# First loads, normalisation and queries inside the first context attention; experts' gathers, sums and normalisation inside the second

### Which function is being tuned?

```python
def _L0_xattn_ref(values, keys, queries, Wv, Wk, Wq, Wo, bo):
    v = (values @ Wv.T).reshape(N, -1, H, D)
    k = (keys @ Wk.T).reshape(N, -1, H, D)
    q = (queries @ Wq.T).reshape(N, -1, H, D)
    energy = jnp.einsum('nqhd,nkhd->nhqk', q, k)
    attn = jax.nn.softmax(energy / jnp.sqrt(jnp.float32(E)), axis=3)
    out = jnp.einsum('nhql,nlhd->nqhd', attn, v).reshape(N, -1, H * D)
    return out @ Wo.T + bo
...
def _moe_ffn(x, wr, w1, b1, w2, b2):
...
    y = (jnp.einsum('ecf,efd->ecd', h, w2) + b2[:, None, :]) * (1.0 - MOE_TOKEN_DROPOUT)
    y1 = y[top1, jnp.minimum(s1, C - 1)]
    y2 = y[top2, jnp.minimum(s2, C - 1)]
    return g1[:, None] * y1 + g2[:, None] * y2
...
def _L1_xattn_ref(x, cond_k, cond_v, w_proj, b_proj):
    q = x.reshape(B, T, H, d) * scale
    k = cond_k.reshape(B, S, H, d) * scale
    v = cond_v.reshape(B, S, H, d)
    scores = jnp.einsum('bthd,bshd->bhts', q, k)
    w = jax.nn.softmax(scores.astype(jnp.float32), axis=-1).astype(scores.dtype)
    out = jnp.einsum('bhts,bshd->bthd', w, v).reshape(B, T, W)
    return out @ w_proj.T + b_proj
...
x = x + _L0_xattn_ref(ctx, ctx, _layernorm(x), ...)
x = x + _L0_attn_ref(_layernorm(x), ...)
x = x + _L0_ffn_ref(_layernorm(x), ...)        # self attention, then x + moe
x = x + _L1_xattn_ref(_layernorm(x), ctx, ctx, ...)
x = x + _L1_attn_ref(_layernorm(x), ...)
x = x + _L1_ffn_ref(_layernorm(x), ...)
```

### Which lines change?

The loads, the normalisation and the query projection go into the block of the first attention. Each load has a semaphore of its own; context block 0 and two weights are issued by ScalarE, the rest by SyncE. Tiles are turned and projected two at a time: the first pair ahead of the scores, the others within batches 1, 5 and 9. The output bias is broadcast at load and added to X by GpSimd, in place of a matmul. In the expert block the gathers and sums go; they are in the block of the second context attention, through a ring of eight. The first four tiles are summed and normalised ahead of VectorE's first maximum, tiles 4 to 7 are summed in batches 1 and 2 and scaled in batch 4; the pairs are turned ahead of the scores and in batches 1, 5 and 7. The copies of context values for batches 0 and 1, and the clearing of their tiles, move from GpSimd to VectorE.

```diff
-def context_attention_stage(nc, stage, X, QT, par_q, half, twice, ident, ctxT_d, ctx_d, WkT, WvT, WoT, bo, ones, others=(), others_loaded=None):
+def first_attention_stage(nc, stage, X, eps, xnT, QT, par_q, half, twice, ident, x_d, ctxT_d, WqT, WkT, WvT, WoT, bo, firsts, constants, others, others_loaded):
...
+        def querying(c):
+            return [(("q", c), (query_taken, ONE + c + 1))]
+        uses += projections(0) + turning(0) + projections(1) + querying(0)
         for n in range(B):
...
             for r in range(4):
                 uses.append(((n, r), transposed(n, r)))
                 if r == 1 and n % 2 == 0 and n > 0:
                     uses.append((("out", n // 2 - 1), (x_added, ONE + n // 2)))
+                if r == 1 and n % 4 == 1 and n // 4 + 1 < CH:
+                    uses += turning(n // 4 + 1)
+            if n % 4 == 1 and n // 4 + 1 < CH:
+                uses += querying(n // 4 + 1)
             uses += projections(n + 2)
         uses.append((("out", NT - 1), (x_added, ONE + NT)))
...
+                def load_rows(g):
+                    sp.dma_start(X[:, 2 * g:2 * g + 2, :], x_d.rearrange("(t p) d -> p t d", p=P)[:, 2 * g:2 * g + 2, :]).then_inc(x_in[g], 16)
+                load_rows(0)
+                sp.dma_start(ident[:, :], firsts["ident"]).then_inc(turn_in, 16)
+                load_rows(1)
+                sp.dma_start(*firsts["WqT"]).then_inc(wq_in, 16)
+                load_rows(2)
+                load_rows(3)
+                load_context(1)
+                for dst, src in firsts["rest"]:
+                    sp.dma_start(dst, src).then_inc(rest_in, 16)
                 each = -(-len(others) // (B - NB + 1))
...
-                    sp.wait_ge(*others_loaded)
+                for n in range(2, B):
+                    load_context(n)
+                    for dst, src, sem in others[(n - 2) * each:(n - 1) * each]:
...
                 def queries(t):
+                    pool.wait_ge(query_taken, ONE + t // 2 + 1)
                     if t >= 2:
                         pool.wait_ge(s_mm, ONE + 4 * (2 * t - 2))
                     for e in range(2):
                         nc.gpsimd.tensor_scalar(qpair[t % 2][:, :, :, e, :], QT[:, :, t * P:(t + 1) * P].rearrange("p m (j q) -> p m j q", j=2), par_q[:, e:e + 1], None, ALU.mult).then_inc(q_ready, 1)
...
+                def add_bias(t):
+                    pool.wait_ge(normed.scaled, ONE + t + 1)
+                    nc.gpsimd.tensor_tensor(X[:, t, :], X[:, t, :], bo[:, :], ALU.add).then_inc(bias_added, 1)
...
-                queries(0)
                 for j in range(2):
                     nc.gpsimd.memset(vals[j][:, :, :, :, :], 0.0).then_inc(zeroed, 1)
-                pool.wait_ge(zeroed, ONE + 2)
-                if not projected:
-                    take_values(0)
+                pool.wait_ge(rest_in, ONE + 16 * len(firsts["rest"]))
+                queries(0)
+                queries(1)
                 for n in range(B):
-                    if n % 2 == 0 and n // 2 + 1 < NT:
-                        queries(n // 2 + 1)
-                    if not projected and n + 1 < B:
-                        take_values(n + 1)
+                    if n % 2 == 0:
+                        if 2 <= n // 2 + 1 < NT:
+                            queries(n // 2 + 1)
+                        add_bias(n // 2)
                     spread_out(n)
...
+                def turn(c):
+                    if c == 0:
+                        pe.wait_ge(turn_in, ONE + 16)
+                    acc = work_bank(("turned", c))
+                    pe.wait_ge(normed.scaled, ONE + 2 * c + 2)
+                    for k in range(KD):
+                        for i in range(2):
+                            mm = nc.tensor.transpose(acc[:, (2 * k + i) * P:(2 * k + i + 1) * P], normed.rows[:, 2 * c + i, k * P:(k + 1) * P], ident[:, :])
+                    mm.then_inc(turned, 1)
+                def query(c):
+                    if c == 0:
+                        pe.wait_ge(wq_in, ONE + 16)
+                    acc = work_bank(("q", c))
+                    pe.wait_ge(turned_taken, ONE + c + 1)
+                    for m in range(KD):
+                        for k in range(KD):
+                            mm = nc.tensor.matmul(acc[:, m * 2 * P:(m + 1) * 2 * P], WqT[:, k, m * P:(m + 1) * P], xnT[:, k, c * 2 * P:(c + 1) * 2 * P], start=(k == 0), stop=(k == KD - 1))
+                    mm.then_inc(query_mm, 1)
...
+                    if n == 0:
+                        pe.wait_ge(rest_in, ONE + 16 * len(firsts["rest"]))
                     pe.wait_ge(spread_ready, ONE + n + 1)
...
                     acc = work_bank(("out", t))
                     for k in range(KD):
...
-                        nc.tensor.matmul(acc[:, 0:D], headsT[:, 2 * k:2 * k + 2, :], WoT[:, k, :], start=(k == 0), stop=False)
-                    nc.tensor.matmul(acc[:, 0:D], ones[0:1, :], bo[0:1, :], start=False, stop=True).then_inc(out_mm, 1)
...
-                for n in range(2 if projected else 0):
-                    keys_of(n)
-                    values_of(n)
+                        mm = nc.tensor.matmul(acc[:, 0:D], headsT[:, 2 * k:2 * k + 2, :], WoT[:, k, :], start=(k == 0), stop=(k == KD - 1))
+                    mm.then_inc(out_mm, 1)
+                keys_of(0)
+                values_of(0)
+                turn(0)
+                keys_of(1)
+                values_of(1)
+                query(0)
                 scores(0)
                 for n in range(B):
+                    ahead = n // 4 + 1 if n % 4 == 1 and n // 4 + 1 < CH else None
                     for r in range(4):
                         transposes(n, r)
                         if r == 1 and n % 2 == 0 and n > 0:
                             output(n // 2 - 1)
+                        if r == 1 and ahead is not None:
+                            turn(ahead)
                     if n + 1 < B:
                         scores(n + 1)
-                    if projected and n + 2 < B:
+                    if ahead is not None:
+                        query(ahead)
+                    if n + 2 < B:
...
+                nc.scalar.dma_start(ctxT[0][:, :, :], ctxT_d[0].rearrange("(k p) s -> p k s", p=P)).then_inc(ctx_in[0], 16)
+                nc.scalar.dma_start(*firsts["WkT"]).then_inc(wk_in, 16)
+                nc.scalar.dma_start(*firsts["WvT"]).then_inc(wv_in, 16)
+                act.wait_ge(constant, ONE + 1)
+                for g in range(CH):
+                    normed.roots(act, g)
+                take_keys(0)
+                take_values(0)
+                take_turned(0)
+                take_keys(1)
+                take_values(1)
+                take_query(0)
                 for r in range(4):
                     exps(0, r)
                 for n in range(B):
+                    ahead = n // 4 + 1 if n % 4 == 1 and n // 4 + 1 < CH else None
                     for r in on_act:
                         take_transposed(n, r)
+                    if ahead is not None:
+                        take_turned(ahead)
...
+                    if ahead is not None:
+                        take_query(ahead)
+                    if n + 2 < B:
...
                 def add(t):
                     dve.wait_ge(out_mm, ONE + t + 1)
+                    dve.wait_ge(bias_added, ONE + t + 1)
                     nc.vector.tensor_tensor(X[:, t, :], bank(("out", t))[:, 0:D], X[:, t, :], ALU.add).then_inc(x_added, 1)
+                nc.vector.memset(eps[:, :], EPS).then_inc(constant, 1)
+                for tile, value in constants:
+                    nc.vector.memset(tile, value).then_inc(constant, 1)
+                for g in range(CH):
+                    dve.wait_ge(x_in[g], ONE + 16)
+                    normed.moments(dve, 2 * g)
+                    normed.moments(dve, 2 * g + 1)
+                    if g >= 1:
+                        normed.inverses(dve, g - 1)
+                    normed.variances(dve, g)
+                    if g >= 1:
+                        normed.scale(dve, 2 * g - 2)
+                        normed.scale(dve, 2 * g - 1)
+                normed.inverses(dve, CH - 1)
+                normed.scale(dve, NT - 2)
+                normed.scale(dve, NT - 1)
                 for r in range(4):
                     maxima(0, r)
...
+def plain_context_attention_stage(nc, stage, X, eps, slot, weight, y_d, y_out, QT, par_q, half, twice, ident, ctxT_d, ctx_d, WoT, bo, others=(), others_loaded=None):
...
+    RING = 8
+    TURNED_BESIDE = {1: 1, 5: 2, 7: 3}
...
+        uses = [(("turned", 0), (turned_taken, ONE + 1))]
         for n in range(B):
             for r in range(4):
                 uses.append(((n, r), transposed(n, r)))
                 if r == 1 and n % 2 == 1 and n > 1:
                     uses.append((("out", n // 2 - 1), (x_added, ONE + n // 2)))
+                if r == 1 and n in TURNED_BESIDE:
```

(132 more changed lines are left out.)

107 lines of the change are left out of this document (46 added, 61 removed).

### What does the profiler show before the change?

The page is one execution under the profiler, slowest core; times in us unless marked ns, Lnnn a source line. Parts: engine busy times, 40 slices in busy tenths (PEclk is TensorE's granted clock), DMA queues, the critical chain, the costliest instruction groups (busy, mean ns, idle before and its releaser), DMA issues. The chain is left out here.

```text
span 1019.1 us, 20044 instructions
## 1 busy us (share of the span) xinstructions
PE 844.6 (83%) x7412; PEld 630.0 (62%) x7412; DVE 585.1 (57%) x1368; ACT 429.7 (42%) x1255; POOL 336.4 (33%) x464
## 2 busy tenths in 40 slices
PE   3699999794999999949787199995189996686998
PEld 2577777441899999834455188884167774474344
DVE  2145555556799999873585232331458885473651
ACT  2366566365745542024463000000246662763630
POOL 0212111033799999610140810002344431151000
PEclk9899999797899999976896599998569997898999
DMA  2411530000000000000200236631155210000001
GB/s 87 138 30 39 174 111 2 1 1 1 1 1 1 1 2 1 1 1 0 83 3 8 93 112 197 204 106 57 49 163 178 86 44 1 2 3 1 0 1 42
DMA packets 45142, 51.59 MB, mean 51 GB/s; under 512 B 7190, under 2 KB 40708, under 8 KB 44918
## 3 DMA queue, kind: packets, MB, share of 16 engines
q1 hardware_dynamic: 41318, 44.13, 13.8%
q0 software_dynamic: 1536, 4.08, 1.2%
q10 hardware_dynamic: 2192, 2.10, 0.6%
HBM read 43.07 MB, written 7.34 MB: 49 GB/s over the span
## 5 line engine op out<-in xcount | busy, mean ns | idle before, releaser
L656 POOL TENSOR_TENSOR r_faded<-r_state,rec_f 128x256 f32<-128x256 f32 x128 | 82.3, 643 | 17.7 <-DVE r_state L635 7.8
L683 PE MATMUL r_u_ps<-r_t_in,l_same_head 128*128 128x256 f32 x256 | 87.5, 423 | 0.0
L662 POOL TENSOR_TENSOR r_q_in<-r_state,rec_q 128x256 f32<-128x256 f32 x128 | 82.3, 643 | 0.3 <-DVE r_state L635 0.2
L690 PEld LDWEIGHTS r_o_ps<-l_head_of,r_q_in 128*128 128x128 f32 x512 | 76.9, 191 | 7.0 <-POOL r_q_in L662 0.4
L1231 ACT ACTIVATE a_prob<-a_s_ps,a_negmax 128x256 f32<-128x256 f32 x128 | 59.1, 490 | 37.2 <-DVE a_negmax L1256 37.2
L969 ACT ACTIVATE a_prob<-a_s_ps,a_negmax 128x256 f32<-128x256 f32 x128 | 59.3, 490 | 18.7 <-DVE a_negmax L1003 18.7
L690 PE MATMUL r_o_ps<-l_head_of,r_q_in 128*128 128x8 f32 x512 | 65.2, 236 | 0.3 <-POOL r_q_in L662 0.3
L628 DVE TENSOR_TENSOR r_update<-r_u_ps,rec_k 128x256 f32<-128x256 f32 x128 | 55.2, 432 | 7.1 <-PE r_u_ps L683 7.1
L1741 PE MATMUL m_h_ps<-m_rowsT,l_w 128*128 128x256 f32 x256 | 58.0, 387 | 0.3 <-ACT m_rowsT L1784 0.3
L1003 DVE TENSOR_REDUCE a_negmax<-a_s_ps 128x2 f32<-128x512 f32 x64 | 39.8, 684 | 31.1 <-PE a_s_ps L891 31.1
L635 DVE TENSOR_TENSOR r_state<-r_update,r_faded 128x256 f32<-128x256 f32 x128 | 54.4, 425 | 4.4
(11 more groups left out here) (318 smaller groups left out, 2014.1 us busy)
## 6 DMA issues: line engine op xcount, KB each, us to landing
l_w<-in_B_w SPq DMA_DIRECT2D x16, 1024.0 KB, 6.0
a_ctxT<-in_ctxT SPq DMA_DIRECT2D x32, 256.0 KB, 2.8
a_ctx<-in_ctx SPq DMA_DIRECT2D x16, 256.0 KB, 4.5
expert_rows<-ffn_zeros SPq DMA_DIRECT2D x8, 256.0 KB, 3.1
m_rows<-expert_rows SPq DMA_DIRECT2D x8, 256.0 KB, 5.9
expert_out<-m_y ACTq DMA_DIRECT2D x7, 256.0 KB, 6.7
all_X<-in_x SPq DMA_DIRECT2D x4, 256.0 KB
l_b<-in_B_b SPq DMA_DIRECT2D x1, 1024.0 KB
```

The lines of the kernel that those rows point to most:

```text
L656: nc.gpsimd.tensor_tensor(faded[m][:, :, :], state[(t + 1) % 2][m][:, :, :], row("f", t, m), ALU.mult).then_inc(faded_ready[m], 1)
L662: nc.gpsimd.tensor_tensor(q_in[t % 2][m][:, :, :], state[t % 2][m][:, :, :], row("q", t, m), ALU.mult).then_inc(q_ready[m], 1)
L683: nc.tensor.matmul(u_ps[t % 2][m][:, 0:B, :], same_head[:, :], t_in[m][:, :, :], start=False, stop=True).then_inc(u_mm[m], 1)
L690: mm = nc.tensor.matmul(o_ps[:, 2 * m + c, :, t % U], q_in[t % 2][m][:, c * (B // 2):(c + 1) * (B // 2), :], head_of[:, :], start=True, st ...
```

### How fast was the old version?

| | |
|---|---|
| median of 3 runs | 1019.51 us (1017.07 to 1020.38) |
| profiled execution, its own time | 1020.91 us |
| span of its profile | 1019.1 us |
| mean granted TensorE clock | 0.896 |
| TensorE busy | 844.6 us (83%) |
| VectorE busy | 585.1 us (57%) |
| ScalarE busy | 429.7 us (42%) |
| GpSimd busy | 336.4 us (33%) |

### Faster or slower?

Run time went down by 2.8%.

The changed kernel took 990.75 us (median of 4 runs, 989.34 to 992.36) against 1019.3 us (median of 4): a ratio of 0.9723, with a 95% interval of 0.9699 to 0.9748. It is 28.5 us faster; 35 were forecast. The time lies in the forecast's range of 973 to 996 us.

What follows compares the result with a forecast made beforehand. TensorE was taken to set the pace inside both context attentions and to idle ahead of each. From 1019.5 us, net 18 us at the first and 17 us at the second came off: 984.5, rounded to 984 us, 80% range 973 to 996.

Steps and rivals of the forecast that it cites:

- First lead-in: Start to first scores of the first attention: keys near 7 us, scores near 22 us, 22 us earlier.
- First loop: First attention's loop: three turns and query projections move in, less eight bias matmuls, 4 us back.
- Second lead-in: First gather to first scores of the second attention: scores need only four gathers and two tiles, 21 to 23 us earlier.
- Second loop: Second attention's loop: remaining gathers, sums, scales and three turns move in; slack takes a part, 5 us charged.
- the case for a slower kernel: Both loops: GpSimd's gathers, VectorE's sums and work-bank waits stretch them over 35 us, ending near 1025 us; chance of slower 0.02.

Runs made afterwards that it cites:

- all three edits in the first order: Changed kernel without roots and sums of tiles 4 to 7, turns in batches 1, 6 and 8, GpSimd's queries not moved: 987.91 us, ratio 0.97.
- the last order: Changed kernel without roots and sums of tiles 4 to 7, turns in batches 1, 6 and 8, queries spread last in batch 6: 981.48 us, ratio 0.9641.

### Why the kernel became faster, and where the prediction was off

**The main cause.** Both context attentions keep TensorE nearly full, and ahead of each it stood mostly idle while loads, gathers and normalisation ran in blocks of their own. The change puts that work inside the attentions and starts TensorE after a small part of it. The first scores now come 20.9 us after the start, not 44.1, and in the second attention 15.5 us after the first gather, not 36.8: 44.5 us gained. Some 16 us are lost again: 1.6 in the first loop, 12.5 in the second, 2.0 in the untouched last stretch, which lay between 171.3 and 174.2 us over ten kernels. That leaves 28.5 us, 1019.3 to 990.75. With the first part alone (loads, first normalisation and queries inside the first attention) the kernel took 999.24 us, and with the second alone (gathers, sums and normalisation inside the second attention) 1010.73 us, against 1017.61: 18.4 and 6.9 us.

**First lead-in: right.** Forecast were keys from about 7 us and first scores near 22 us, 22 us earlier. Measured were 5.9 and 20.9 us, 23.2 us earlier. The same chain of projections set it, and at its end GpSimd's spreading of the queries, for which TensorE stood 2.7 us.

**First loop: charged somewhat too high.** Three turns and query projections less the eight bias matmuls were to cost 4 us; the loop grew by 1.6 us, from 145.2 to 146.8. Over the eight kernels with this part it took 146.8 to 148.4 us, and in the two without it 145.2 and 143.8, so the cost lies between 1.6 and 4.6 us. Its turns stand in batches where no output projection takes a bank, and all its roots are taken ahead of the first exponential.

**Second lead-in: right in size, in part by luck.** Forecast were 21 to 23 us, measured 21.3. The path to the scores was the one named: four gathers, two tiles, the turn, the queries. But the forecast had the first scores 13.4 us after the first gather and then 2 us in which VectorE's work on four tiles held the first maximum. In the trace the scores themselves came 2.2 us later than that, at 15.5 us, as GpSimd stood 3.8 us behind its eighth gather for the turned tiles; VectorE was done by then and stood 1.3 us for the scores.

**Second loop: the step that failed.** The prediction charged 5 us for the sums, scales and turns that move into this loop, on the ground that VectorE's slack takes a part. The loop grew by 12.5 us, from 107.3 to 119.8. VectorE's sums were real but only 3.3 us of it: with the sums of tiles 4 to 7 left out, the steps (the time from one batch's reciprocal to the next) from batch 1 to 3 went back from 8.7 and 7.7 to 6.1 and 7.0 us. Two further causes had no term in the charge; the second of them, the ring of banks, was named only in the case for a slower kernel:

- ScalarE takes the roots for tiles 4 to 7 between exponentials, and loads another function table before and after. From the first table load to the next exponential it was 3.1 us, 2.6 us of it the two loads; TensorE stood 1.5 us, and the granted clock then fell to 0.50 for about 3.5 us. The step from batch 4 to 5 took 10.5 us, not 7.0. In the kernel before the roots stood in a block with no exponentials. With the turns already moved (next point) this step took 10.1 us, and with the roots and sums left out as well 7.0 us again; by subtraction the roots are 3.0 us of the loop (116.2 less 109.9 less the 3.3 of the sums). With the roots alone left out the loop fell by 2.7 us.
- The turns of the third and fourth pair stand in batches whose output projection also takes one of three work banks of PSUM. The batch's last transpose then waits for the add that frees the output's bank, and the add comes behind two maxima of the next batch: 1.1 us each time, and behind the second of these waits a second fall of the clock. With those turns one batch later, and GpSimd's queries of one batch moved behind its factors, the loop fell by 3.6 us to 116.2 us.

The three together were nearly all: with roots and sums of tiles 4 to 7 left out and the turns and queries moved, the loop took 109.9 us and the kernel 981.48 us. GpSimd still issued the gathers in that loop, so this can cost no more than the 2.6 us that it takes above the 107.3 us of before. Of these 2.6 us, 0.8 stand in the step with the first turn, where the clock also rose later (16.4 and not 15.7 us after the first scores), and 0.3 to 0.4 us in each of five later steps. The three turns that move into the loop are about 1.6 us of TensorE by estimate (0.52 us from the start of a turn to the next scores, three times); what makes up the rest was not tested.

**On the roots,** the Trainium skill, "ScalarE: Activation LUTs", section "What ACT_TABLE_LOAD costs", states a load of about 1283 ns plus a drain of about 1380 ns at each switch of a set. This trace agrees with the load, 1.28 us, but the next activation started 1.30 and 1.29 us after the start of the load, both times; a switch cost 1.3 us here, and the measurement decides.

**On the clock,** the granted clock was 1.00 until TensorE had waited 1.5 us, with further waits of up to 1.4 us in the 20 us before, and then 0.50, with the engine busy again. Those earlier waits are not needed for it: with the sums left out they were gone, and the clock fell behind a wait of 1.4 us all the same. Nor does each wait bring a fall: behind one of 1.1 us it fell in some kernels and not in others, and behind one of 2.2 us it stayed up with only the two turns moved, and fell for about ten microseconds with sums and roots left out as well. The Trainium skill, "TensorE: Matmul & The Clock Gate", section "HAM oscillation — how this bites in real kernels", tells of waits of 3 to 5 us between bursts that put the array back to half its clock, so that the next burst runs cold. The rows agree that the burst behind a wait can run cold; the waits here were shorter, and the measurement decides. A stretch of 3.5 us at half speed, with TensorE full, costs by estimate 1.75 us; the step from batch 7 to 8 took 8.4 us with such a fall and 6.8 us without, behind the same bank wait.

**The forecast as a whole** was 984 us, 7 us below the measured time and within its range. The miss is that of the second loop, 12.5 us in place of 5. By the runs of the parts alone the first part gave 18.4 us, where 18 were forecast, and the second 6.9 in place of 17; by the trace of the changed kernel they gave 21.6 and 8.8 us, and the last stretch took 2.0 us. The first part's 21.6 is one execution: over the eight kernels with it the last heads came 18.9 to 21.8 us earlier than in the kernel before. The case for a slower kernel named waits for VectorE and for the ring of banks in the early batches, which did come; but both loops together lost 14.1 us, and not 35 or more.

### What carries over to other kernels?

Before work is moved into a full loop, list for each engine what it brings there besides its own length: a function on ScalarE that needs another table, a use of a shared ring of banks that shifts every later wait, an order in GpSimd's program that puts a late input ahead of an early one. In this loop an engine's slack by busy time did not pay for these. Moving the extra uses of the ring into iterations that have a place free, with GpSimd's order mended, took 3.6 us off the loop, by one trace of each kernel; the whole kernel's ratio to the kernel before, 0.971, is within the spread of the 0.9723 of the changed kernel. Putting the function with the other table ahead of the loop, or on another engine, was not tested in the second loop; in the first attention all roots stand ahead of the first exponential, and its loop grew by 1.6 us only.

### What did the runs show that was not expected?

- Falls of the clock are not tied to one place. In the changed kernel and in the one with the second part alone they stood at the same two places of the second loop, about 44 and 68 us after the first scores. With the roots left out there was one, at 50 us; with all three edits in the first order one of ten microseconds, at 57 us; with the last order none. Each edit that took away a wait also moved or removed a fall, and single edits did not sum: in the loop they gave 2.7, 1.4 and 4.7 us for roots, turns and sums alone, 3.0 us for the three together in the first order, and 9.9 us in the order without TensorE's waits.
- A wait added by an experiment can hide its gain. Moving two turns by one batch brought 1.4 us; moving GpSimd's queries of one batch behind its factors as well brought 3.6 us.
